# First layer norm on GpSimd, tanh gate, channel mix in turns from attention's last two steps on, second norm and stores by parts

**Profiler page.** The page is one execution under the profiler, slowest core; times in us unless marked ns, Lnnn a source line. Parts: engine busy times, 40 slices in busy tenths (PEclk is TensorE's granted clock), DMA queues, the critical chain, the costliest instruction groups (busy, mean ns, idle before and its releaser), DMA issues.

```text
span 382.4 us, 8336 instructions
## 1 busy us (share of the span) xinstructions
PE 319.5 (84%) x2832; PEld 183.7 (48%) x2832; DVE 322.1 (84%) x582; ACT 233.1 (61%) x432; POOL 164.5 (43%) x288
## 2 busy tenths in 40 slices
PE   5968757989999999999999999999999884877700
PEld 2534334644556455455555555555555433555500
DVE  2887679888999999999999999999999425699974
ACT  2332310657777677677687687777768764755533
POOL 8654430333353333433443344334433430567633
PEclk9999985599999999999999999999999998899965
DMA  4499982122423422332333323332240100000007
GB/s 149 165 259 351 341 303 68 29 70 70 121 73 77 108 61 63 102 93 59 87 90 82 87 65 78 85 89 65 78 101 18 31 2 1 1 2 0 0 2 219
DMA packets 25848, 35.79 MB, mean 94 GB/s; under 512 B 5328, under 2 KB 15312, under 8 KB 25808
## 3 DMA queue, kind: packets, MB, share of 16 engines
q1 hardware_dynamic: 25808, 35.28, 32.7%
HBM read 22.15 MB, written 12.58 MB: 91 GB/s over the span
## 4 chain that ended last, share of the span: by engine, by line
PE 40%; DVE 28%; SPq 10%; issue 9%; DMA 4%; ACT 4%; POOL 2%; DVEq 1%; POOLq 0%; ACTq 0%
DVE nmax L644 15%; PE ps_av L420 12%; PE single L382 10%; PE pair L348 7%; SPq L225 3%; PE single L446 3%; SPq L226 3%; DVE nmax_t L673 2%; PE pair L335 2%; DMA sin<-in_rope_sin 2%; DVE stats L699 2%; PE pair L300 1%; PE single L429 1%; DMA xt<-in_x_t 1%; SPq L234 1%
## 5 line engine op out<-in xcount | busy, mean ns | idle before, releaser
L545 ACT ACTIVATE probs<-single 128x512 f32<-128x512 f32 x320 | 172.3, 598 | 70.9 <-PE single L382 69.9
L644 DVE TENSOR_REDUCE nmax<-pair 128x8 f32<-128x1024 f32 (+2 forms) x160 | 188.2, 1211 | 11.5 <-PE pair L335 11.4
L891 POOL TENSOR_SCALAR_AFFINE_SELECT probs<-probs 128x512 f32<-128x512 f32 x128 | 79.7, 634 | 141.0 <-ACT probs L545 140.9
L382 PE MATMUL single<-qa,ka 64*128 64x384 f32 (+3 forms) x512 | 88.2, 374 | 4.8 <-DMA qa<-nmax_t 2.4
L420 PE MATMUL ps_av<-probs,vs 128*32 128x512 f32 (+3 forms) x1024 | 89.1, 444 | 0.1
L348 PE MATMUL pair<-ka,qa 62*128 62x512 f32 (+3 forms) x512 | 73.8, 354 | 12.2 <-DVE nmax L644 9.9
L382 PEld LDWEIGHTS single<-qa,ka 64*128 64x128 f32 x512 | 48.2, 191 | 68.8 <-ACT probs L545 59.3
L348 PEld LDWEIGHTS pair<-ka,qa 62*128 62x128 f32 x512 | 47.4, 197 | 19.7 <-DVE nmax L644 13.2
L335 PE MATMUL pair<-of_key,of_query 64*128 64x256 bf16 (+1 forms) x320 | 45.8, 271 | 0.0
L300 PE MATMUL pair<-xt,wqk_t 128*128 128x512 f32 x64 | 33.0, 664 | 11.5 <-DMA xt<-in_x_t 11.4
L861 POOL TENSOR_TENSOR rot<-rot_a,rot_b 128x512 f32<-128x512 f32 x16 | 22.8, 1430 | 19.7 <-DVE rot_b L640 13.7
(11 more groups left out here) (71 smaller groups left out, 293.7 us busy)
## 6 DMA issues: line engine op xcount, KB each, us to landing
ka<-k_rows SPq DMA_DIRECT2D x128, 64.0 KB, 2.6
qa<-q_rows SPq DMA_DIRECT2D x128, 64.0 KB, 2.7
q_rows<-split SPq DMA_DIRECT2D x8, 512.0 KB, 4.1
k_rows<-split SPq DMA_DIRECT2D x8, 512.0 KB, 4.2
xt<-in_x_t SPq DMA_DIRECT2D x8, 256.0 KB, 5.1
k_rows<-split SPq DMA_DIRECT2D x8, 256.0 KB, 4.4
z_all<-in_x SPq DMA_DIRECT2D x8, 256.0 KB, 3.0
out<-z_all SPq DMA_DIRECT2D x4, 512.0 KB, 4.1
```

The costliest lines, as they stand in the source:

```text
L382: return pe.matmul(bank_of("p2", n, t)[:, at:at + T - 128 * j], ka[rows, cc, tok + 128 * j:tok + 128 * j + 128], qa[rows, cc, tok + 128 * ...
L545: act.activation(probs[:, n % 2, t, :], bank_of("p2", n, t)[:, :], ACT.Exp, scale=SCALE).then_inc(S["exp_done"], 1)
L644: return dve.tensor_reduce(dst, src, AX.X, ALU.max, negate=True)
L891: pool.affine_select(out=view, in_=view, compare_op=ALU.is_ge, fill=0.0, base=0, pattern=[[0, view.shape[1]], [1, 128]], channel_multiplie ...
```

**Starting point.**

| what | value |
|---|---|
| time, median of 3 | 382.05 us (382.03 to 383.07) |
| the profiled execution's own time | 384.15 us |
| its span | 382.4 us |
| PE, DVE, ACT, POOL busy | 319.5, 322.1, 233.1, 164.5 us |
| granted TensorE clock, mean | 0.939 |
| last exponential of attention begins | 312.47 us |
| last sum of the channel mix begins | 366.45 us |

**Task.**

```
def attn(x, W_qkv, W_out):                       # 8 batches, 512 tokens, 128 channels, 16 heads of 8
    q, k, v = split(heads(x @ W_qkv.T)); q, k = rope(q), rope(k)
    s = where(causal, q @ k.T / sqrt(8), -inf)
    return merge(softmax(s) @ v) @ W_out.T
def ffn(x, W_r, W_k, W_v, mu_r, mu_k):           # channel mix
    x_prev = shift x by one token, zeros first
    xr = mu_r * x + (1 - mu_r) * x_prev;  xk = mu_k * x + (1 - mu_k) * x_prev
    return sigmoid(xr @ W_r.T) * (square(relu(xk @ W_k.T)) @ W_v.T)
layernorm(x) = (x - mean(x)) / sqrt(var(x) + 1e-5)
x = layernorm(x + attn(x));  x = layernorm(x + ffn(x))
```

**Change tried.** The first norm is worked out for each batch on GpSimd, one step after its sum, between two causal masks, with `pow` in place of ScalarE's square root, and written over z_all; the copy of x1 is gone. The gate is tanh of half the input, and (1 + tanh) is multiplied in, with W_v halved once. Turn 0 of the channel mix lies in step 30 (MIX), and each engine does its part of turn s - 30 between its parts of step s; four banks of the maxima's PSUM pairs hold x1t, k, v and r, one each. The second norm is done on GpSimd for batches (0, 1), (2, 3), (4, 5), 6 and 7 in turn, the outputs are made by DVE (two of four blocks) and ACT (the other two), and each part is stored by a DMA of its own.

```diff
+STEP = ("B1", "x1t", "max", "p0", "av0", "p2", "B0", "fk", "av1", "p4", "A1", "fv", "turn", "C", "p6", "fr", "project",
+        "unit", "av3", "av2", "p8", "A0")
+
+
+MIX = NN - 2
+LAST = NN + 10
+
+TOGETHER = ((0, 1), (2, 3), (4, 5), (6,), (7,))
 
 
 def unit_of(s):
...
             "p2_ready exp_done v_slot mask_done av_done o_ready den_ready "
             "otok_ps ot_ready z_stats "
-            "norm_chain var_ready std_ready x1_ready x1_kept x1_ps x1t_ready scaled "
...
-            for s in range(-2, NN + 3):
+            def mix_transposes(n):
+                if n == 0:
+                    pe.wait_ge(S["pair_free"], len(FIRST) * NN)
+                pe.wait_ge(S["x1_ready"], n + 1)
+                after(pe, S["x1t_ready"], n)
+                for j in range(NB):
+                    mm = pe.transpose(ps_x1t[:, 128 * j:128 * j + 128], z_all[:, n * NB + j, :], ident[:, :])
+                mm.then_inc(S["x1_ps"], 1)
+
+            def mix_k(n):
+                if n == 0:
+                    pe.wait_ge(S["ffn_in"], 16)
+                pe.wait_ge(S["mix_k"], n + 1)
+                after(pe, S["relu_done"], n)
+                pe.matmul(ps_k, ffn_t[:, 1, :], mixed[:, n % 2, 1, :], start=True, stop=True).then_inc(S["fk_ps"], 1)
+
+            def mix_r(n):
+                pe.wait_ge(S["mix_r"], n + 1)
+                after(pe, S["gate_ready"], n)
+                for j in range(NB):
+                    mm = pe.matmul(ps_r[:, 128 * j:128 * j + 128], mixed[:, n % 2, 0, 128 * j:128 * j + 128],
+                                   ffn_t[:, 0, :], start=True, stop=True)
+                mm.then_inc(S["r_ps"], 1)
+
+            def mix_v(n):
+                if n == 0:
+                    pe.wait_ge(S["wv_ready"], 1)
+                pe.wait_ge(S["sq_done"], n + 1)
+                after(pe, S["gated_done"], n)
+                for j in range(NB):
+                    mm = pe.matmul(ps_fv[:, 128 * j:128 * j + 128], k_sq[:, n % 2, 128 * j:128 * j + 128],
+                                   ffn_t[:, 2, :], start=True, stop=True)
+                mm.then_inc(S["fv_ps"], 1)
+
+            for s in range(-2, LAST):
+                turn = s - MIX
                 for what in STEP:
                     if what in FIRST:
                         if s + 2 < NN:
                             first_pass(s + 2, what)
+                    elif what == "x1t":
+                        if 0 <= turn < B:
+                            mix_transposes(turn)
+                    elif what == "fk":
+                        if 0 <= turn - 1 < B:
+                            mix_k(turn - 1)
+                    elif what == "fr":
+                        if 0 <= turn - 1 < B:
+                            mix_r(turn - 1)
+                    elif what == "fv":
+                        if 0 <= turn - 2 < B:
...
-            for s in range(0, NN + 3):
-                scored = s < NN
+            def mix_copy(n):
+                act.wait_ge(S["x1_ps"], n + 1)
+                after(act, S["mix_r"], n - 1)
+                copy(x1_t[:, n % 2, 1:T + 1], ps_x1t).then_inc(S["x1t_ready"], 1)
+
+            def mix_scaled(n, a, name):
+                act.wait_ge(S["x1t_ready"], n + 1)
+                after(act, S[name], n)
+                act.activation(scaled[:, a, :], x1_t[:, n % 2, 1:T + 1], ACT.Copy,
+                               scale=mu[:, a:a + 1]).then_inc(S["scaled"], 1)
+
+            def mix_relu(n):
+                act.wait_ge(S["fk_ps"], n + 1)
+                after(act, S["sq_done"], n - 1)
+                act.activation(k_relu[:, n % 2, :], ps_k, ACT.Relu).then_inc(S["relu_done"], 1)
+
+            def mix_gate(n):
+
+                act.wait_ge(S["r_ps"], n + 1)
+                after(act, S["gated_done"], n - 1)
+                act.activation(gate[:, n % 2, :], ps_r, ACT.Tanh, scale=0.5).then_inc(S["gate_ready"], 1)
+
+            def outputs(i):
...
+            for s in range(0, LAST):
+                scored, turn = s < NN, s - MIX
+                if turn == -1:
+                    act.wait_ge(S["mu_in"], 32)
+                    act.wait_ge(S["ffn_in"], 16)
+                    act.activation(ffn_t[:, 2, :], ffn_t[:, 2, :], ACT.Copy, scale=0.5).then_inc(S["wv_ready"], 1)
                 if scored:
-                    exps(s, 0, 6)
+                    exps(s, 0, 2)
+                if 0 <= turn < B:
+                    mix_copy(turn)
+                    mix_scaled(turn, 1, "mix_k")
+                if scored:
+                    exps(s, 2, 4)
+                if 0 <= turn - 1 < B:
+                    mix_relu(turn - 1)
+                if scored:
+                    exps(s, 4, 6)
+                if 0 <= turn < B:
+                    mix_scaled(turn, 0, "mix_r")
                 if batch_of(s) is not None:
                     batch_out(batch_of(s))
                 if scored:
                     exps(s, 6, 8)
+                if 0 <= turn - 1 < B:
+                    mix_gate(turn - 1)
                 if s >= 2 and s % 2 == 0 and (s - 2) // 2 < NU:
                     unit_out((s - 2) // 2)
                 if scored:
                     exps(s, 8, 10)
...
-                if s == NN:
-                    dve.wait_ge(S["z_stats"], (B - 1) * NB)
-                    variances(0, B - 1)
-                if s == NN + 1:
-                    inverse_roots(1, 0, B - 1)
+            def mix_input(n, a, name, nth):
+                after(dve, S["r_ps"], n - 1)
+                dve.wait_ge(S["scaled"], 2 * n + nth)
+                dve.scalar_tensor_tensor(out=mixed[:, n % 2, a, :], in0=x1_t[:, n % 2, 0:T],
+                                         scalar=mu_rest[:, a:a + 1], in1=scaled[:, a, :],
+                                         op0=ALU.mult, op1=ALU.add).then_inc(S[name], 1)
+
+            def mix_gated(n):
+                dve.wait_ge(S["fv_ps"], n + 1)
+                dve.wait_ge(S["gate_ready"], n + 1)
+                after(dve, S["z2_ready"], n)
+                dve.scalar_tensor_tensor(out=gated[:, :], in0=gate[:, n % 2, :], scalar=1.0, in1=ps_fv,
+                                         op0=ALU.add, op1=ALU.mult).then_inc(S["gated_done"], 1)
+
+            def mix_stats(n):
+                dve.wait_ge(S["z2_ready"], n + 1)
+                for j in range(NB):
+                    dve.bn_stats(stats[:, n * NB + j, :], z_all[:, n * NB + j, :]).then_inc(S["z2_stats"], 1)
+
+            def outputs(i):
+                dve.wait_ge(S["norm_ready"], i + 1)
+                for n in TOGETHER[i]:
+                    for j in range(2):
+                        at = n * NB + j
+                        last = dve.tensor_scalar(z_all[:, at, :], z_all[:, at, :], mean[:, at:at + 1],
+                                                 rstd[:, at:at + 1], ALU.subtract, ALU.mult)
+                last.then_inc(S["out_ready"], 1)
+
+            for s in range(-2, LAST):
+                turn = s - MIX
+                if turn == -1:
+                    dve.wait_ge(S["mu_in"], 32)
+                    dve.tensor_scalar(mu_rest[:, :], mu[:, :], -1.0, 1.0, ALU.mult, ALU.add).then_inc(S["mu_ready"], 1)
+                    dve.wait_ge(S["mu_ready"], 1)
+                if 0 <= turn - 3 < B:
+                    mix_stats(turn - 3)
+                for i, together in enumerate(TOGETHER):
+                    if together[-1] == turn - 4:
+                        outputs(i)
...
+                    elif what == "fk":
+                        if 0 <= turn < B:
+                            mix_input(turn, 1, "mix_k", 1)
+                    elif what == "fv":
+                        if 0 <= turn - 2 < B:
+                            mix_gated(turn - 2)
+                    elif what == "fr":
+                        if 0 <= turn < B:
+                            mix_input(turn, 0, "mix_r", 2)
                 if batch_of(s) is not None:
                     batch_stats(batch_of(s))
...
+            chain = [0]
+
+            def link(ins):
+
+                chain[0] += 1
+                ins.then_inc(S["norm_chain"], 1)
+                wait(S["norm_chain"], chain[0])
+
+            def moments(lo, hi):
+
+                at = slice(lo * NB, hi * NB)
+                m_even, q_even, m_odd, q_odd = (stats[:, at, a] for a in (1, 2, 4, 5))
+                h, v = half[:, at], var[:, at]
+                link(pool.tensor_tensor(h, m_even, m_odd, ALU.subtract))
+                link(pool.tensor_scalar(h, h, 0.5, None, ALU.mult))
+                pool.tensor_tensor(v, q_even, q_odd, ALU.add)
+                link(pool.tensor_tensor(mean[:, at], h, m_odd, ALU.add))
+                pool.tensor_tensor(h, h, h, ALU.mult)
+                link(pool.tensor_scalar(v, v, 1.0 / D, EPS, ALU.mult, ALU.add))
+                link(pool.tensor_tensor(v, v, h, ALU.add))
+                return pool.tensor_tensor(rstd[:, at], v, power[:, at], ALU.pow)
+
+            def first_norm(n):
+                wait(S["z_stats"], NB * (n + 1))
```

(175 more changed lines are left out.)

40 lines of the change are left out of this document (10 added, 30 removed).

**Predicted.** VectorE limited the old channel-mix turns, with a serial tail behind; new turns take about 4.6 us. First gating near 318 us, eighth near 357 (32 + 6 + 1), then gating, sum, norms, outputs and store: 368.3; predicted 368, range 360 to 376.

**Effect.** New time over old: 1.0721, so slower.

The changed kernel takes 409.98 us (median of 4 runs, 407.49 to 411.65) where the kernel before took 382.04 us beside it: a ratio of 1.0721, 95% interval 1.0659 to 1.0783. It is 27.9 us slower. The profiled execution has its own time of 407.49 us and a span of 405.8 us.

The account below looks back on a forecast made before the run.

Parts of the forecast that it names:

- 318 us to the first gating: Channel mix start: with two turns begun inside attention steps 30 and 31, the first gating falls near 318 us.
- 39 for seven turns: First to eighth gating, ending near 357 us: 32, plus 6 for outputs, plus 1 for batch 7's projection.
- 11.3 behind the eighth gating: Tail: gating 0.7, sum 1.5, norms of batches 6 and 7 2.4 each, outputs 0.8, store near 3.5 us.
- GpSimd small norm work to seven earlier steps: Attention: first-norm work on GpSimd in seven steps falls mostly where it waits for exps; 1 us allowed in all.
- The two early turns: Attention steps 30 and 31: the two channel-mix turns started inside them add about 4 us to those steps.
- Wait for about eight chained GpSimd operations: Turns where outputs are due: the wait, estimated at 0.3 us per operation, costs about 2 us more, three times.
- as forecast (4.6): Channel-mix turn: gating 0.7, sum 1.57, statistics four times 0.27, mixed input 0.74 and hand-overs, about 4.6 us.
- The named way to the other side: Seven attention steps' masks and row maxima pushed back 1.5 us each, single-buffered turns of 6 us: 389 us; slower given 0.05.

**Why the prediction was wrong.**

The forecast was 368 us, faster by 14; the measurement is 409.98, slower by 27.9. The main cause of the slowdown is where the first layer norm's four normalising operations were put on GpSimd: between the last two causal masks of an attention step. With those operations alone moved ahead of the second mask of the next two steps, same engine and same work, the kernel took 384.47 us, 25.5 us less; with the first norm of seven batches left out altogether it took 384.43.

The forecast's sum had three parts, 318 us to the first gating, 39 for seven turns, 11.3 behind the eighth gating. In the trace they are 342.4, 49.7 and 13.6. The differences, 24.4, 10.7 and 2.3, make up the distance from 368.3 to the span of 405.8.

- **"GpSimd small norm work to seven earlier steps: there it mostly waits for exps, so I allow 1 us in all": this step failed.** GpSimd was busy 43% of the time, but its operations run in the order of the program, so what counts is the gap into which each falls. In the kernel before it waited 1.2 us ahead of the first mask, 2.9 ahead of the second and 0.6 ahead of the last in the first such step. The moments and the power (3.4 us) fell into the 2.9 and delayed the second mask by 0.5 us; the normalising (3.15 us) fell into the 0.6. It takes 0.79 us a block, where VectorE had taken 0.28 with GpSimd idle, and no term of the forecast priced it. The 2.5 us by which it overran its gap and the 0.5 went one for one into the split of the row maxima, the next link of the chain: 3.0 us in each of six steps, 23.6 us with the steps behind them. With a multiplication in place of the power, 0.84 us shorter, these steps took 10.5 us in place of 11.0.
- **The other ways this could have come out.** VectorE's reductions take 1,210 ns against 1,211 before, so they were not slowed by GpSimd's work, and the normalising operations in their new place took slightly longer (0.83 us) and cost nothing.
- **The two early turns (about 4 us in steps 30 and 31): about 2 us too low.** With the normalising moved, 19.8 us lay between the start of the last split and that of the last exponential, where 13.5 did before. That the whole of attention began 2.2 us sooner hid as much, and the first gating came at 320.6 us, where 318 was forecast.
- **"Wait for about eight chained GpSimd operations, which I estimate at 0.3 us each, and cost about 2 us more, three times": under-sized by half.** The 0.3 us stood on no row. It is ten operations; nine of them are near the estimate (3.0 us with their waits), but the power of 128x8 takes 1.67 us, so that a norm takes 4.7 us where 2.4 was counted. With the normalising moved and the second norms of batches 0 to 5 left out, the seven turns took 36.4 us in place of 48.6, 4.1 us for each norm, where 2 were forecast. The time fell by 13.0 us, from 384.5 to 371.5.
- **Batch 7's first norm had no term in the turns.** Without the three second norms the turns took 36.4 us where the forecast leaves 33. Six of the seven took 4.5 us on average, as forecast (4.6); the one in which GpSimd makes batch 7's first norm took 9.4. GpSimd spent 4.5 us on the moments and the power and 3.1 on the normalising there, and VectorE's statistics waited for the sum queued behind them:

```profile
340.34 0.88 DVE L729 BATCH_NORM_STATS2 stats<-z_all 128x6 f32<-128x128 f32 x4 [6.59 <-POOL z_all L859]
```

  No run left this norm out, so its price is read from the trace alone. With it, the 14.5 us by which the kernel with the normalising moved still missed the forecast (span 382.8 against 368.3) are accounted for: 2.6 ahead of the first gating, 6.2 for the three second norms beyond their 6, 3.4 in the other turns, 2.3 at the end.
- **The clock was not in the forecast.** The turns before ran at a granted clock of 1.00; from 345 to 395 us the changed kernel has a mean of 0.77, a mixture of stretches at 2.4 and at 1.2 GHz. It fell after PE had stood idle for 4.8 us while GpSimd made the first of the second norms and VectorE waited for it, as two rows of PE's timeline show, the same pair of channel matmuls ahead of that pause and behind it:

```profile
353.60 1.02 PE L466 MATMUL pair<-mixed,ffn_t 128*128 128x512 f32 x2
...
361.66 2.07 PE L466 MATMUL pair<-mixed,ffn_t 128*128 128x512 f32 x2 [4.81 <-DVE mixed L715]
```

  Without three of the norms the mean over the turns was 0.85, and 0.66 between 332 and 342 us, in the turn with batch 7's first norm. How much of the 13.0 us is the clock's and how much the wait's no run here separates.
- **The end, 11.3 us forecast: 13.6.** Two norms one behind the other took 3.9 us each in place of 2.4. The store was shorter than the 3.5 us allowed: it was issued at 403.07 us, 2.7 before the span's end.
- **The named way to the other side (masks and maxima 1.5 us later in seven steps, 389 us) was the right mechanism at less than half its size**: 23.6 us over six steps are 3.9 us a step. The chance of 0.05 given to slower left it no room.

**What to carry to other kernels.**

Before work goes to an engine "with time to spare", list its gaps in one period, each with what ends it and what the engine releases next, and fit the pieces by duration into gaps: the same 22 us of work (28 operations of 0.79 us) cost 25.5 us in one place and nothing that could be measured in another. Take its durations from a row of that engine, or bound them widely; GpSimd took nearly three times VectorE's for the same operation, and for a power five to eight times what it took for a multiplication. A norm that the next turn waits for is priced as a chain, operation by operation, and its price includes everything queued in order behind it. The clock may be part of it: here it fell in these waits.

**What the runs showed of the hardware.**

GpSimd's tensor_scalar with two per-partition columns took 0.79 us for 128x128, four in 3.15 us; in the kernel before four of the same on VectorE took 1.11 us with GpSimd idle, and 2.06 us beside a sum on GpSimd:

```profile
330.17 1.11 DVE L732 TENSOR_SCALAR x<-z_all,mean,rstd 128x128 f32<-128x128 f32 x4
...
334.36 2.06 DVE L732 TENSOR_SCALAR x<-z_all,mean,rstd 128x128 f32 x4
```

The Trainium skill (GPSIMD Engine Reference, Engine selection) says that for elementwise work GpSimd is about 2 times slower with two inputs and roughly at line rate with one. For this operation, one tensor input and two columns, the trace doesn't agree: 2.8 times, against VectorE with GpSimd idle. The Trainium skill (Perfetto Trace Analysis, GPSIMD Engine Instruction) advises timing GpSimd by the spacing of starts rather than by the reported spans; by such a spacing, from the first of the four to the mask behind them (127.90 to 131.01), one takes 0.78 us, which agrees with its span.

The power on GpSimd, from the second norms of the changed kernel and of the one with a multiplication in its place:

```profile
388.68 1.67 POOL L835 TENSOR_TENSOR rstd<-var,power 128x8 f32<-128x8 f32 x1
...
396.40 1.04 POOL L835 TENSOR_TENSOR rstd<-var,power 128x4 f32<-128x4 f32 x1
```

```profile
381.48 0.20 POOL L835 TENSOR_TENSOR rstd<-var,power 128x8 f32<-128x8 f32 x1
...
387.73 0.20 POOL L835 TENSOR_TENSOR rstd<-var,power 128x4 f32<-128x4 f32 x1
```

In these rows a multiplication takes 0.20 us at either width; the power takes 0.84 us more for 4 columns and 1.47 for 8, about 0.16 us for each column beyond the fourth.
